# Three instructions moved in a six-stage pipeline: output rows on ScalarE, the copy and the low part of a layer's result across the iteration border

### What does this kernel compute?

```python
x = layernorm(x + L0(x, adj))   # two GAT layers (4 heads, then 1 head), FFN, residual, layernorm
x = layernorm(x + L1(x, adj))   # masked attention, 8 heads of 32, with q, k, v and output projection
...
# L0: each GAT layer
e = f1[:, :, :, None] + f2[:, :, None, :]
e = jnp.where(e > 0, e, LEAKY_ALPHA * e)
e = jnp.where(adj[None, None] > 0, e, NEG_INF)
attn = jax.nn.softmax(e, axis=-1)
out = jnp.einsum('bhnm,bhmo->bhno', attn, Wh)
...
h = jax.nn.elu(heads)
out = jax.nn.elu(second_layer)
y = jnp.maximum(out @ w1 + b1, 0.0) @ w2 + b2 + out
```

### Which lines change?

Three moves; no instruction is added or dropped. On ACT the output rows `out_s` go from ahead of the copy of `x1_t` to behind the exponential of the first heads (`gat_exp_0`), directly ahead of the second `qk_pt` copy. On ACT the high copy of `gat2_g` goes from the end of the iteration into the next, behind the two slopes. On DVE its low part goes from the end of the iteration into the next, between the two score halves (leaky maximum and row maximum of heads 0, 1 and of heads 2, 3).

```diff
--- before.py
+++ after.py
@@ -671,6 +671,9 @@
                         act.wait_ge(pe_done[f"add_scores_done_{hp}"], n_a)
                         act.activation(flat(add_p[:, 2 * hp:2 * hp + 2], "h b m"), at(f"add_scores_{hp}")[:], ACT.Copy,
                                        scale=SLOPE).then_inc(act_done[f"slope_{hp}"], 1)
+                if D:
+                    act.wait_ge(dve_done["gat2_ready"], n_d)
+                    act.activation(gat2_gp[0][:], gat2_g, ACT.Copy).then_inc(act_done["gat2_high"], 1)
 
 
                 def add_exp(hp):
@@ -761,6 +764,19 @@
                     act.wait_ge(pe_done["v_done"], n_c)
                     act.activation(v_s[:].rearrange("p b h d -> p (b h d)"), at("v")[:], ACT.Copy)\
                         .then_inc(act_done["v_ready"], 1)
+                if D:
+                    act.wait_ge(pe_done["x1_t_done"], n_d)
+                    act.activation(x1_t[0][:].rearrange("p k b n -> p (k b n)"), at("x1_t")[:], ACT.Copy)\
+                        .then_inc(act_done["x1_t_high"], 1)
+                if B:
+                    act.wait_ge(pe_done["add2_scores_done"], n_b)
+                    for b in range(G):
+                        a = act.activation(add2_z[:, b], at("add2_scores")[:, b * P:(b + 1) * P], ACT.Identity,
+                                           bias=wh2[:, b, F:F + 1])
+                    a.then_inc(act_done["add2_sum_f"], 1)
+                if A:
+                    act.wait_ge(pe_done["gat_done_0"], n_a)
+                    act.activation(gat_e[:, 0, :], at("gat_0")[:], ACT.Exp, bias=-1.0).then_inc(act_done["gat_exp_0"], 1)
                 if E:
                     par = g["E"].base % 2
                     act.wait_ge(pool_done["shift2_ready"], n_e)
@@ -770,19 +786,6 @@
                         a = act.activation(out_s[:, par, b], y2[:, par, b], ACT.Identity, bias=shift2[:, b:b + 1],
                                            scale=rstd2[:, b:b + 1])
                     a.then_inc(act_done["out_ready"], 1)
-                if D:
-                    act.wait_ge(pe_done["x1_t_done"], n_d)
-                    act.activation(x1_t[0][:].rearrange("p k b n -> p (k b n)"), at("x1_t")[:], ACT.Copy)\
-                        .then_inc(act_done["x1_t_high"], 1)
-                if B:
-                    act.wait_ge(pe_done["add2_scores_done"], n_b)
-                    for b in range(G):
-                        a = act.activation(add2_z[:, b], at("add2_scores")[:, b * P:(b + 1) * P], ACT.Identity,
-                                           bias=wh2[:, b, F:F + 1])
-                    a.then_inc(act_done["add2_sum_f"], 1)
-                if A:
-                    act.wait_ge(pe_done["gat_done_0"], n_a)
-                    act.activation(gat_e[:, 0, :], at("gat_0")[:], ACT.Exp, bias=-1.0).then_inc(act_done["gat_exp_0"], 1)
                 if it.first(1):
                     act.wait_ge(prepared["out_scores_copied"], 1)
                     act.activation(wo_w[0][:], stage_wo, ACT.Copy).then_inc(prepared["wo_high"], 1)
@@ -830,9 +833,6 @@
                     act.wait_ge(pe_done["gat2_done"], n_b)
                     act.activation(gat2_e.rearrange("p k b n -> p (k b n)"), at("gat2")[:], ACT.Exp,
                                    bias=-1.0).then_inc(act_done["gat2_exp"], 1)
-                if B:
-                    act.wait_ge(dve_done["gat2_ready"], n_b)
-                    act.activation(gat2_gp[0][:], gat2_g, ACT.Copy).then_inc(act_done["gat2_high"], 1)
 
             iterations(act, body)
 
@@ -958,16 +958,25 @@
                     dve.tensor_tensor(b1_c[:], b1_c[:], bank["d1"][:, 512:512 + KC], ALU.subtract)\
                         .then_inc(prepared["b1_ready"], 1)
                     dve.wait_ge(prepared["b1_ready"], 1)
-                if A:
-                    for hp in range(HA // 2):
-                        dve.wait_ge(act_done[f"slope_{hp}"], n_a)
-                        p2 = flat(add_p[:, 2 * hp:2 * hp + 2], "h b m")
-                        dve.tensor_tensor(p2, at(f"add_scores_{hp}")[:], p2, ALU.max)\
-                            .then_inc(dve_done[f"leaky_{hp}"], 1)
-                        dve.wait_ge(dve_done[f"leaky_{hp}"], n_a)
-                        dve.tensor_reduce(add_max[:, hp * HA // 2 * G:(hp + 1) * HA // 2 * G],
-                                          add_p[:, 2 * hp:2 * hp + 2].rearrange("p h b m -> p (h b) m"), AX, ALU.max,
-                                          negate=True).then_inc(dve_done[f"add_max_{hp}"], 1)
+
+                def leaky_max(hp):
+                    dve.wait_ge(act_done[f"slope_{hp}"], n_a)
+                    p2 = flat(add_p[:, 2 * hp:2 * hp + 2], "h b m")
+                    dve.tensor_tensor(p2, at(f"add_scores_{hp}")[:], p2, ALU.max)\
+                        .then_inc(dve_done[f"leaky_{hp}"], 1)
+                    dve.wait_ge(dve_done[f"leaky_{hp}"], n_a)
+                    dve.tensor_reduce(add_max[:, hp * HA // 2 * G:(hp + 1) * HA // 2 * G],
+                                      add_p[:, 2 * hp:2 * hp + 2].rearrange("p h b m -> p (h b) m"), AX, ALU.max,
+                                      negate=True).then_inc(dve_done[f"add_max_{hp}"], 1)
+
+                if A:
+                    leaky_max(0)
+                if D:
+                    dve.wait_ge(act_done["gat2_high"], n_d)
+                    dve.tensor_tensor(flat(gat2_gp[1][:], "k b n"), flat(gat2_g, "k b n"),
+                                      flat(gat2_gp[0][:], "k b n").bitcast(F32), ALU.subtract).then_inc(dve_done["gat2_low"], 1)
+                if A:
+                    leaky_max(1)
 
                 def qk_minus_max(half):
                     dve.wait_ge(pe_done[f"qk_scores_done_{half}"], n_c)
@@ -1138,10 +1147,6 @@
                     dve.wait_ge(act_done["gat2_exp"], n_b)
                     dve.scalar_tensor_tensor(out=flat(gat2_g, "k b n"), in0=flat(gat2_e, "k b n"), scalar=1.0,
                                              in1=at("gat2")[:], op0=ALU.min, op1=ALU.max).then_inc(dve_done["gat2_ready"], 1)
-
-                    dve.wait_ge(act_done["gat2_high"], n_b)
-                    dve.tensor_tensor(flat(gat2_gp[1][:], "k b n"), flat(gat2_g, "k b n"),
-                                      flat(gat2_gp[0][:], "k b n").bitcast(F32), ALU.subtract).then_inc(dve_done["gat2_low"], 1)
 
             iterations(dve, body)
 
```

More of the change, by code:

```diff
@@ L763, in body @@
                         .then_inc(act_done["v_ready"], 1)
[L764 to L768, removed]
-                    for b in range(G):
-                        a = act.activation(out_s[:, par, b], y2[:, par, b], ACT.Identity, bias=shift2[:, b:b + 1],
-                                           scale=rstd2[:, b:b + 1])
-                    a.then_inc(act_done["out_ready"], 1)
                 if D:
@@ L785, in body @@
                     act.activation(gat_e[:, 0, :], at("gat_0")[:], ACT.Exp, bias=-1.0).then_inc(act_done["gat_exp_0"], 1)
+                if E:
+                    par = g["E"].base % 2
+                    act.wait_ge(pool_done["shift2_ready"], n_e)
+                    if g["E"].base >= 2:
+                        act.wait_ge(stored[par], g["E"].half().times(16).value())
+                    for b in range(G):
+                        a = act.activation(out_s[:, par, b], y2[:, par, b], ACT.Identity, bias=shift2[:, b:b + 1],
+                                           scale=rstd2[:, b:b + 1])
+                    a.then_inc(act_done["out_ready"], 1)
                 if it.first(1):
```

### What does the profiler show before the change?

One profiled execution on the slowest core, in us unless ns is written; L12 is line 12 of the kernel. 1 busy time (PEld: TensorE's weight loads), 2 busy tenths in 40 slices (PEclk: granted clock), 3 DMA queues, 4 the chain that ended last, 5 costly groups with the idle time before them and its releaser, 6 DMA issues.

```text
span 1155.4 us, 27130 instructions
## 1 busy us (share of the span) xinstructions
PE 1096.5 (95%) x9688; PEld 1017.0 (88%) x9688; DVE 908.4 (79%) x2735; ACT 889.1 (77%) x2733; POOL 387.1 (34%) x496
## 2 busy tenths in 40 slices
PE   6889999999999999999999999999999999999874
PEld 5778999999999999999999999999999999999763
DVE  2557788888888888888888888888888888888753
ACT  4457778878887887888788788877877887788654
POOL 1333234232333433233343333334323233342321
PEclk9999999999999999999999999999999999999987
DMA  8000010000000000000000000000000000000000
GB/s 266 20 19 20 1 29 29 29 1 29 28 27 27 27 27 4 23 27 27 27 27 27 12 15 27 27 27 27 27 23 4 27 27 27 27 18 20 10 11 18
DMA packets 27874, 32.34 MB, mean 28 GB/s; under 512 B 2694, under 2 KB 23434, under 8 KB 27578
## 3 DMA queue, kind: packets, MB, share of 16 engines
q1 hardware_dynamic: 27184, 31.47, 8.8%
q10 hardware_dynamic: 650, 0.34, 0.1%
HBM read 23.41 MB, written 8.39 MB: 28 GB/s over the span
## 4 chain that ended last, share of the span: by engine, by line
PE 42%; DVE 38%; issue 7%; ACT 7%; POOL 5%; DMA 0%; DVEq 0%; POOLq 0%; ACTq 0%
PE b L383 17%; PE d L560 7%; DVE d L978 5%; PE d L383 5%; DVE stats L935 3%; PE b L646 3%; PE b L625 3%; DVE add_p L965 3%; DVE qk_max L978 3%; DVE qk_p L1013 3%; POOL rstd L858 2%; DVE add_p L1032 2%; DVE gat_gp_low L996 2%; DVE add_max L968 2%; ACT out_s L770 2%
## 5 line engine op out<-in xcount | busy, mean ns | idle before, releaser
L708 ACT ACTIVATE qk_p<-d,qk_max 128x128 f32<-128x128 f32 x512 | 179.3, 411 | 3.4 <-DVE qk_max L978 3.4
L879 POOL TENSOR_TENSOR h_res<-h_res,b_r 128x256 f32<-128x256 f32 x64 | 46.8, 752 | 305.2 <-ACT h_res L699 305.2
L383 PE MATMUL b<-wo_w_high,gat_gp_high 128*128 128x258 f32 x512 | 145.0, 283 | 2.5 <-DVE add_p L965 2.5
L856 POOL TENSOR_TENSOR vare<-mv,eps 128x2 f32<-128x2 f32 x96 | 62.2, 648 | 252.3 <-DVE mv L942 252.3
L383 PE MATMUL b<-wo_w_high,gat_gp_low 128*128 128x258 f32 x512 | 144.2, 282 | 0.0
L383 PE MATMUL b<-wo_w_low,gat_gp_high 128*128 128x258 f32 x512 | 144.1, 282 | 0.0
L718 ACT ACTIVATE wh<-d 128x1024 f32<-128x1024 f32 x64 | 65.7, 1027 | 93.1 <-PE d L383 93.1
L904 POOL TENSOR_TENSOR gat_gp_low<-gat_g,gat_gp_high 128x1024 fp32r<-128x1024 f32 x32 | 77.1, 2409 | 170.9 <-ACT gat_gp_high L803 170.9
L978 DVE CUSTOM_DVE_ANT_0 d<-d,mask 128x128 f32<-128x128 f32 x512 | 130.5, 331 | 2.0 <-issue 2.0
L560 PE MATMUL d<-add_pt,wh 128*128 128x128 f32 x1024 | 128.0, 278 | 3.2 <-ACT wh L718 3.2
L708 ACT ACTIVATION_READ_ACCUMULATOR qk_p<-d,qk_max 128x1 f32 x512 | 128.8, 252 | 0.0
(11 more groups left out here) (182 smaller groups left out, 3574.5 us busy)
## 6 DMA issues: line engine op xcount, KB each, us to landing
x_in<-in_xT SPq DMA_DIRECT2D x32, 256.0 KB, 3.1
x_res<-in_x SPq DMA_DIRECT2D x32, 256.0 KB, 3.2
out_x<-out_s SPq DMA_DIRECT2D x32, 256.0 KB, 2.2
gat_g<-in_W_headsT SPq DMA_DIRECT2D x1, 1024.0 KB, 5.2
wh<-in_W_heads SPq DMA_DIRECT2D x2, 512.0 KB, 7.9
qk_p<-in_W_outT SPq DMA_DIRECT2D x1, 1024.0 KB, 10.8
shared<-in_W_out SPq DMA_DIRECT2D x1, 1024.0 KB, 13.2
qk_pt<-in_w SPq DMA_DIRECT2D x2, 256.0 KB, 8.9
```

Of the source, the lines that this page charges most:

```text
L383: mm = pe.matmul(dst, lhs[a][k], rhs[b][k], start=(k == 0 and i == 0), stop=(k == n - 1 and i == 2))
L708: a = act.activation(qk_p[:, r, ob, b, :], at(f"qk_scores_{half}")[:, j * P:(j + 1) * P], ACT.Exp, bias=mx[:, j:j + 1], scale=-1.0, accum_ ...
L856: pool.tensor_tensor(vare[:], var, eps[:], ALU.add).then_inc(vare_ready, 1)
L879: p = pool.tensor_tensor(h_res[:, b], h_res[:, b], b2_r[:], ALU.add)
```

### How long did it take before?

| | before |
|---|---|
| time, median of 3 (lowest to highest) | 1158.05 us (1155.63 to 1159.9) |
| the profiled execution: time, span | 1157.43 us, 1155.4 us |
| PE busy | 1096.5 us (95%) |
| DVE busy | 908.4 us (79%) |
| ACT busy | 889.1 us (77%) |
| chain that ended last, by engine | PE 42%; DVE 38%; issue 7%; ACT 7%; POOL 5% |
| idle of DVE before `gat2` low part, 300 to 900 us | 12.6 us in 18 |
| idle of ACT before `out_s`, 300 to 900 us | 18.5 us in 18 |
| mean granted TensorE clock | 0.988 |

### What happened to the run time?

New time over old: 1.0159, so slower.

The changed kernel takes 1175.73 us (median of 5 runs, 1174.35 to 1179.11) against 1158.05 us before. The ratio is 1.0159, with a 95% interval of 1.014 to 1.0179: slower.

The account below looks back on a forecast made before the run. The prediction took TensorE to bound the kernel: the border moves gain nothing, the output rows cost 0.77 us in each of 27 iterations, 20.8 us, so 1158 + 21 = 1179 us, range 1163 to 1186 us (8 times in 10).

Parts of the forecast that it names:

- TensorE bounds the kernel in the middle, almost without a gap: On TensorE mid-kernel: instructions follow one another almost without a gap; a stall put in has nothing behind to absorb it.
- The rows delay the attention product by 0.77 us in each of 27 iterations: Ahead of mha_t: rows' 1.00 us less 0.23 us earlier x1_t copy, so 0.77 us later each iteration, 20.8 us.
- Nothing up to the next x1_t gives it back: On TensorE behind mha_t: everything shifts by 0.77 us, and nothing up to the next x1_t recovers it.
- The q product starts up to 0.2 us earlier, but that only moves idle time: On TensorE ahead of mha_t: q can start up to 0.2 us earlier, but mha_t still waits.
- The border gives DVE slack, not the kernel time: At the iteration border: DVE loses its 0.70 us wait, but TensorE didn't wait for the parts, so it gains nothing.
- The rival: Chain through DVE (38%) and output rows limits: 0.70 and 0.23 us off each iteration, 1133 us; faster: chance 0.09.

### Why was the prediction right, and where one step missed?

**The main cause.** The output rows, about 1.0 us of ScalarE work in each iteration, left a place in which ScalarE was idle and went into a stretch in which it has no free time: from the x1_t copy at 561.23 us to the p2_t copy at 568.34 us ScalarE is listed with no idle time in the kernel before. There they delay the copy of the transposed attention weights (`qk_pt`), and TensorE, which has almost no gap otherwise, stands idle 0.87 us in front of the attention product (`mha_t`) of each iteration. With the rows moved alone the kernel took 1178.14 us against 1157.83, the iteration was 34.27 us instead of 33.52, and 27 iterations of 0.75 us are the whole 20.3 us. With both moves at the iteration border kept and one of the two rows put back the idle time fell to 0.40 us and the time to 1162.61 us.

**TensorE bounds the kernel in the middle, almost without a gap: nearly right.** The kernel before still had 0.38 us of stalls in each 33.52 us iteration: with only the moves at the iteration border it ran 33.14 us of TensorE work without a gap. The busy time of TensorE in a stretch of 100 us rose only from 99.58 to 100.00 us, 0.4%, while the iteration became 1.1% shorter. The Trainium skill, "Perfetto Trace Analysis", section "Identifying the Most-Contended Engine", warns that the matmul busy share is no good measure of how close one is to the limit. The trace agrees: of the 1.1% that stalls took, the busy time showed 0.4%.

**The rows delay the attention product by 0.77 us in each of 27 iterations: right.** The step took the rows' 1.00 us less the 0.23 us by which the copy of the transposed first-normalisation result (`x1_t`) could start earlier. Measured from the start of the `x1_t` transposes, the weights' copy starts 3.52 us behind instead of 2.75 (0.77 later), the product 4.65 instead of 3.92 (0.73 later).

**Nothing up to the next x1_t gives it back: right for the rows, not for the whole change.** With the rows alone the iteration became 0.75 us longer. With the whole change it became only about 0.62 us longer (34.12 to 34.18 us instead of 33.51 to 33.55). The difference is ahead of the second feed-forward product (`ffn2`), which starts 0.36 us behind the transposes ahead of it instead of 0.48 to 0.52: the border moves took a stall away there. This is the step below, seen in the sum.

**The q product starts up to 0.2 us earlier, but that only moves idle time: right.** It started 2.10 us behind the transposes instead of 2.32, and 0.87 us of idle time came behind it.

**The border gives DVE slack, not the kernel time: this is the step that failed.** It was argued from the first reader alone: the feed-forward product reads the second layer's parts 1.1 us after they are ready, so TensorE gains nothing. That reader indeed gained nothing. But the kernel before ran at the pace of one chain around the whole iteration, and the copy and the low part at the border are in it. From there it goes along DVE's list and some 20 us later through GpSimd's shift, the output rows, the copy of `x1_t` and its low part to the start of the q product of the next iteration, 33.53 us after the last one. With the border moves alone the kernel took 1151.51 us instead of 1157.83, ratio 0.9947 (0.9931 to 0.9962), and the stall ahead of q and a small one ahead of the second feed-forward product were gone. The page before had a sign of it: DVE had 38% of the chain that ended last. The prediction named this chain as its rival, at 0.93 us per iteration and 1133 us. The rival had the mechanism of the kernel before right and its size wrong: the runs gave 0.38 us, as TensorE is then full.

**In the whole change** little of this gain is left. Moving the rows away takes the stall ahead of q by itself, so the border has only the stall ahead of the second feed-forward product left to give: 34.27 us with the rows alone, about 34.15 with both. In the profiled executions that is 3.7 us less from the first x1_t transposes to the last; ahead of the first it is 2.8 us more, and behind the last 2.4 us more. 1175.73 us for the whole change and 1178.14 with the rows alone have ratios whose intervals overlap (1.014 to 1.0179, and 1.0146 to 1.0205). The predicted 1179 us is 3 us from the measured 1175.73 us. The missed step is worth about that here, and 6.3 us where the rows stay; that the forecast came so close is partly luck, as the rows' move hides most of what the step missed.

**What stays open.** The first x1_t transposes start at 93.4 us in the two kernels with the border as it was (the kernel before, and the one with the rows moved alone), and at 95.2 to 97.7 us in the four with the border moved. In one kernel of each kind the granted clock from 30 to 60 us was the same 0.94, and the starts were 93.4 and 95.2 us: so about 1.8 us there isn't this clock. Which instruction of the start-up loses it wasn't tested. The time behind the last transposes, 33.2 to 37.1 us, follows no such grouping.

### What carries over to other kernels?

Before moving an instruction on an engine that is idle a quarter of the time, find where that idle time lies. Work in a gap that ends with someone else's release can be free. The same 1.0 us of work among copies that a full engine waits for cost 0.87 us ahead of the attention product, and 0.81 us ahead of the second GAT layer's product when it stood one copy later. Sum from start to start, from one fixed event to the product that waits: this gave 0.77 us where 0.73 was measured. And ask of an engine that is relieved not only whether its next reader waits, but what the same engine sets later in the iteration. A large share in the chain that ended last is a sign that there is such a thing. That the share falls is no sign of a gain: DVE's fell from 38% to 4% with the rows moved alone, where the time rose by 20.3 us.

### What was not expected of the hardware?

The granted clock in the start-up differed from one profiled execution to the next: from 30 to 60 us it was 0.94 of the full 2.4 GHz in the kernel before, 0.83 in the whole change and 0.82 with the border alone, and from 300 us to 700 us it was 1.00 in all three. From 1100 to 1150 us, where the pipeline runs empty (these spans end at 1155.4, 1177.3 and 1150.9 us), it was 0.83, 0.83 and 0.66, and TensorE was busy 60%, 74% and 57% of the time:

```profile
30.00:60.00 30.00, 26.60 (x166) 24.97 (x166) 15.58 (x23) 14.24 (x31) 10.06 (x6) 0.82 0.07 19
...
1100.00:1150.00 50.00, 28.35 (x220) 25.59 (x218) 23.26 (x94) 24.48 (x88) 10.88 (x20) 0.66 0.05 17
```

(These are of the kernel with only the border moved. The columns: stretch, its us, busy us with counts of PE, PEld, DVE, ACT and POOL, granted clock, DMA share, GB/s.) The extra 0.87 us of idle time in every iteration of the changed kernel did not lower the clock in the middle: it stayed at 1.00 there.
